# Modulation made directly as columns, batch 0 ahead of batch 1, and new orders of all engines up to the second unit

## The edit

- Each modulation vector is made as columns at once: the weights are the stationary side in blocks of 128 by 128, silu(c) is the moving side with two columns, and four blocks are added up in PSUM. That makes 16 matmuls for each vector, and no row, no copy of a row and no sum of parts. The gates are worked out in PSUM and in a small tile.
- Each group of 512 rows of x is loaded in two halves, and both groups of batch 0 are loaded ahead of the modulation weights.
- Batch 0's groups are normed, transposed and projected first. Batch 1's groups, the gate vectors (2 and 5) and vectors 3 and 4 come behind the first projections and scores of unit 0. GpSimd norms groups 1, 2 and 3 (before 1 and 3).
- The start is written out as far as the end of unit 1's slot, in new orders on all engines. h1_hi has a place of its own, by groups.

The diff, cut to its core:

```diff
-        (ROW_0, ROW_1, COLS_01, ROW_GA, ROW_GB, COLS_G, FIRST_K0, ROW_4, GATES, FIRST_K1, FIRST_Q1, FIRST_Q0, V_0, V_1,
-         SECOND_Q1, V_2, SECOND_K1, V_3, ROW_3, SECOND_K0, COLS_34) = range(21)
+        (COLS_01, FIRST_Q0, FIRST_K0, FIRST_K1, FIRST_Q1, V_3, COLS_G, SECOND_K1, COLS_34, V_1, SECOND_Q1, SECOND_K0,
+         SECOND_Q0, GATES, V_0, V_2, FIRST_Z1, THIRD_Q1, THIRD_K1, FIRST_O4, FIRST_O5, THIRD_K0, FIRST_Z0, FIRST_O6,
+         FIRST_O7, FIRST_O0, FIRST_O1, FIRST_O2, FIRST_O3) = range(29)
...
-            sp.dma_start(x_sb[:, 0], tiles(x_in, 0)).then_inc(x_loaded[0], 16)
+            load_x(0, x_sb[:, 0])
+            load_x(1, x_sb[:, 1])
             load_mod(0, wmod_a[:, 0])
             load_mod(1, wmod_a[:, 1])
-            sp.dma_start(x_sb[:, 1], tiles(x_in, 1)).then_inc(x_loaded[1], 16)
             load_head(wqk_raw[:, :, :, :].rearrange("p k c n -> p (k c n)"), 0, 0, wqk_loaded, 2)
-            sp.dma_start(x_b1[:, 0], tiles(x_in, NG)).then_inc(x_loaded[NG], 16)
             load_wv(0, 0)
-            sp.dma_start(x_b1[:, 1], tiles(x_in, NG + 1)).then_inc(x_loaded[NG + 1], 16)
+            load_x(2, x_b1[:, 0])
+            load_x(3, x_b1[:, 1])
             load_mod(2, wmod_b[:, 0])
             load_mod(5, wmod_b[:, 1])
             load_qk(1, 1)
+            load_head(wo_raw[:, :], 0, 3, wo_loaded)
             sp.dma_start(wr_raw[:, :, :], w_router).then_inc(small_loaded, 16)
             sp.dma_start(br[:, :], b_router).then_inc(small_loaded, 16)
             sp.dma_start(bsu[:, :, :], b_shared_up).then_inc(small_loaded, 16)
-            sp.wait_ge(bank_filled, ROW_GA + 1)
-            load_mod(4, wmod_b[:, 0])
-            sp.wait_ge(bank_filled, ROW_GB + 1)
-            load_mod(3, wmod_b[:, 1])
-
-            def store_h1(g):
+            load_wv(1, 2)
+            load_qk(2, 2)
+            sp.wait_ge(wmod_read, 2)
+            load_mod(3, wmod_b[:, 0])
+            sp.wait_ge(bank_filled, filled(COLS_G))
+            load_mod(4, wmod_b[:, 1])
...
             apply(1, x_sb[:, 1])
-            apply(3, x_b1[:, 1])
+            split_qk(0, None)
+            split_wv(0)
+            split_qk(1, filled(FIRST_Q1))
 
             pool.wait_ge(lnT_done, DC * NG)
             for g in range(NG):
                 for j in range(1, TPG):
                     nc.gpsimd.memset(turned[g][:, :, TPG * g + j, 0:j, :], 0.0).then_inc(turned_zeroed, 1)
-            split_wv(0)
-            for g in range(NG):
-                for dc in range(DC):
-                    pool.wait_ge(h1_hi_done, DC * g + dc + 1)
-                    lo = h1_lo[:, dc, g * W:(g + 1) * W]
-                    nc.gpsimd.tensor_tensor(lo, lo.bitcast(F32), h1_hi[:, dc, g * W:(g + 1) * W].bitcast(F32),
-                                            ALU.subtract).then_inc(h1_lo_done, 1)
-            split_qk(1, FIRST_Q0 + 1)
-            split_wv(1, V_3 + 1)
+            apply(2, x_b1[:, 0])
+            apply(3, x_b1[:, 1], (0, 1))
+            h1_rest(0, (0, 1))
+            apply(3, x_b1[:, 1], (2, 3))
+            h1_rest(0, (2, 3))
+            h1_rest(1, range(DC))
...
             stats(0, x_sb[:, 0])
-            dve.wait_ge(const_done, 1)
-            v.tensor_reduce(add_parts[:, :], ident[:, :].rearrange("p (j c) -> p c j", c=Q4)[:, 0:B, :], AX.X, ALU.add) \
-             .then_inc(parts_ready, 1)
             layer_norm_rstd(0)
-            copy_row(ROW_0, 0)
-            copy_row(ROW_1, 1)
             stats(1, x_sb[:, 1])
+            layer_norm_rstd(1)
             modulation_columns(COLS_01, 0)
-            layer_norm_rstd(1)
-            stats(2, x_b1[:, 0])
             start_lo(0, 0)
             start_hi(0, 1)
-            layer_norm_rstd(2)
             start_lo(0, 1)
+            start_hi(0, 3)
             start_lo(0, 2)
-            stats(3, x_b1[:, 1])
-            start_hi(0, 3)
             start_lo(0, 3)
-            copy_row(ROW_GA, 2)
             start_lo(1, 0)
-            layer_norm_rstd(3)
-            copy_row(ROW_GB, 3)
             start_hi(1, 1)
+            start_hi(1, 3)
             start_lo(1, 1)
             start_lo(1, 2)
-            gates(COLS_G)
-            start_hi(1, 3)
             start_lo(1, 3)
+            stats(2, x_b1[:, 0])
+            start_proj(FIRST_Q0, Q0)
+            layer_norm_rstd(2)
+            stats(3, x_b1[:, 1])
             start_proj(FIRST_K0, K0)
...
-            def mod_row(n, vec, w):
-
-                if n >= 4:
+            def mod_columns(n, half, vec, w):
+
+                if half == 0 and n >= 4:
                     free(n)
                 pe.wait_ge(wmod_loaded[vec], 16)
-                for k in range(DC):
-                    last = mm(ps_x[n % 4][Q4 * k:Q4 * (k + 1), :], sc_cols[:, k, :], w[:, k, :], start=True, stop=True)
-                last.then_inc(bank_filled, 1)
-
-            def mod_columns(n, first, copied):
-
-                if n >= 4:
-                    free(n)
-                pe.wait_ge(bank_emptied, copied + 1)
-                for k in range(2):
-                    for dc in range(DC):
-                        at = (k * DC + dc) * B
-                        last = mm(ps_x[n % 4][:, at:at + B], mod_rows[:, first + k, dc * P:(dc + 1) * P], add_parts[:, :],
-                                  start=True, stop=True)
-                last.then_inc(bank_filled, 1)
+                for dc in range(DC):
+                    at = (half * DC + dc) * B
+                    for k in range(DC):
+                        last = mm(ps_x[n % 4][:, at:at + B], w[:, k, dc * P:(dc + 1) * P], sc[:, k, :], start=(k == 0),
+                                  stop=(k == DC - 1))
+                last.then_inc(bank_filled if half else wmod_read, 1)
...
-            mod_row(ROW_0, 0, wmod_a[:, 0])
-            mod_row(ROW_1, 1, wmod_a[:, 1])
+            mod_columns(COLS_01, 0, 0, wmod_a[:, 0])
             start_transpose(0, (0,))
-            pe.wait_ge(parts_ready, 1)
-            mod_columns(COLS_01, 0, ROW_1)
+            mod_columns(COLS_01, 1, 1, wmod_a[:, 1])
             start_transpose(0, (1, 2, 3))
-            start_transpose(1, (0,))
-            mod_row(ROW_GA, 2, wmod_b[:, 0])
-            start_transpose(1, (1,))
-            mod_row(ROW_GB, 5, wmod_b[:, 1])
-            start_transpose(1, (2, 3))
-            start_transpose(2, (0,))
-            mod_columns(COLS_G, 2, ROW_GB)
-            start_transpose(2, (1, 2))
+            start_transpose(1, range(DC))
             pe.wait_ge(wqk_split, 1)
-            start_proj(FIRST_K0, 0, K0, 0)
-            start_transpose(2, (3,))
-            mod_row(ROW_4, 4, wmod_b[:, 0])
-            start_transpose(3, (0,))
+            start_proj(FIRST_Q0, 0, Q0, 0)
+            start_proj(FIRST_K0, 0, K0)
+            start_proj(FIRST_K1, 0, K1, 1)
+            start_proj(FIRST_Q1, 0, Q1)
+            start_v(3)
+            pe.wait_ge(bank_emptied, FIRST_Q1 + 1)
+            scores(0, 7)
+            scores(0, 6)
+            mod_columns(COLS_G, 0, 2, wmod_b[:, 0])
+            scores(0, 5)
+            scores(0, 4)
+            mod_columns(COLS_G, 1, 5, wmod_b[:, 1])
+            start_transpose(2, (0, 1))
+            pe.wait_ge(wqk_split, 2)
+            start_proj(SECOND_K1, 1, K1)
+            start_transpose(2, (2, 3))
+            first_scores(3)
+            mod_columns(COLS_34, 0, 3, wmod_b[:, 0])
+            start_v(1)
+            start_transpose(3, range(DC))
+            mod_columns(COLS_34, 1, 4, wmod_b[:, 1])
+            start_proj(SECOND_Q1, 1, Q1)
+            first_scores(2)
+            first_scores(1)
+            start_proj(SECOND_K0, 1, K0)
+            first_scores(0)
+            start_proj(SECOND_Q0, 1, Q0)
+            pe.wait_ge(bank_emptied, SECOND_K0 + 1)
+            scores(1, 7)
             free(GATES)
             pe.wait_ge(gates_ready, 1)
             nc.tensor.transpose(ps_x[GATES % 4][0:3 * B * DC, 0:P], gate_cols[:, :, :, :].rearrange("p v b c -> p (v b c)"),
                                 ident[:, :]).then_inc(bank_filled, 1)
-            start_transpose(3, (1, 2))
-            start_proj(FIRST_K1, 0, K1, 1)
-            start_transpose(3, (3,))
-            start_proj(FIRST_Q1, 0, Q1)
-            start_proj(FIRST_Q0, 0, Q0)
-            pe.wait_ge(bank_emptied, FIRST_Q1 + 1)
-            pe.wait_ge(ln_affine, DC * TG - 2)
-            scores(0, 7)
+            scores(1, 6)
             start_v(0)
-            pe.wait_ge(ln_affine, DC * TG)
-            scores(0, 6)
-            scores(0, 5)
-            start_v(1)
-            scores(0, 4)
-            pe.wait_ge(wqk_split, 2)
-            start_proj(SECOND_Q1, 1, Q1)
-            pe.wait_ge(bank_emptied, FIRST_Q0 + 1)
-            scores(0, 3)
             start_v(2)
-            scores(0, 2)
-            start_proj(SECOND_K1, 1, K1)
-            scores(0, 1)
-            scores(0, 0)
-            start_v(3)
-            mod_row(ROW_3, 3, wmod_b[:, 1])
-            start_proj(SECOND_K0, 1, K0)
```

(261 more changed lines are left out.)

148 lines of the change are left out of this document (64 added, 84 removed).

## The program it belongs to

```python
# x: (2, 1024, 512); 16 heads of 128; c: (2, 512); wmod: (512, 6 * 512)
mod = (silu(c) @ wmod).reshape(2, 6, 1, 512)
sa, ca, ga, sb, cb, gb = (mod[:, k] for k in range(6))
ga = (2 * (ga >= 0) - 1) * maximum(abs(ga), 0.25)      # gb the same
h = layernorm(x) * (1 + ca) + sa
x = x + ga * attention(h)      # causal, W_Q W_K W_V per head, then W_O
h = layernorm(x) * (1 + cb) + sb
x = x + gb * moe(h)            # 2 shared and 6 routed experts of hidden size 256
```

## Where the time went without the edit

| | |
|---|---|
| median of three runs | 1695.36 us (1693.03 to 1701.15) |
| the profiled execution | 1694.2 us, its span 1692.5 us |
| PE busy | 1663.9 us (98%) |
| DVE, POOL, ACT busy | 1046.7, 788.2, 658.6 us (62%, 47%, 39%) |
| mean DMA rate | 107 GB/s |
| PE busy in 0 to 50 us, from the sum of its windows | 32.7 us |
| granted TensorE clock, 17 to 25 us | 0.50 |
| PE waits for DVE hT_lo | 9.1 us in 2 waits, the longest 6.6 us |
| PE waits for POOL pT_lo, for ACT probs | 1.3 us, 1.3 us |

### One profiled run, no edit

One profiled execution on the slowest core, in us unless ns is written; L12 is line 12 of the kernel. 1 busy time (PEld: TensorE's weight loads), 2 busy tenths in 40 slices (PEclk: granted clock), 3 DMA queues, 4 the chain that ended last, 5 costly groups with the idle time before them and its releaser, 6 DMA issues.

```text
span 1692.5 us, 25998 instructions
## 1 busy us (share of the span) xinstructions
PE 1663.9 (98%) x8605; PEld 1427.8 (84%) x8605; DVE 1046.7 (62%) x1801; ACT 658.6 (39%) x1317; POOL 788.2 (47%) x582
## 2 busy tenths in 40 slices
PE   6999999999999999999999999999999999999998
PEld 4889888898888988889888888887778888888886
DVE  6576776867767678676766767668743333333345
ACT  4454444544445444554444544446531111111111
POOL 4465555655557555566555755549722120220200
PEclk7999999999999999999999999999999999999999
DMA  8664455444554567544555445546301110110002
GB/s 286 182 173 111 120 124 128 114 112 121 124 127 113 164 180 209 137 112 113 123 124 126 114 108 127 123 108 194 109 1 38 38 38 0 37 37 0 0 0 99
DMA packets 82290, 181.71 MB, mean 107 GB/s; under 512 B 18961, under 2 KB 18985, under 8 KB 81470
## 3 DMA queue, kind: packets, MB, share of 16 engines
q1 hardware_dynamic: 82238, 181.04, 39.6%
HBM read 69.81 MB, written 10.50 MB: 47 GB/s over the span
## 4 chain that ended last, share of the span: by engine, by line
PE 92%; POOL 4%; DVE 2%; DMA 1%; issue 1%; SPq 0%; ACT 0%; DVEq 0%; POOLq 0%
PE ps_x L1719 21%; PE ps_x L1720 20%; PE ps_x L1721 20%; PE ps_s L1795 11%; PE ps_s L1719 6%; PE ps_s L1721 6%; PE ps_s L1720 6%; POOL pT_lo L650 2%; DMA wmod_b<-w_mod 1%; PE ps_s L1758 0%; PE ps_x L1733 0%; POOL xb L667 0%; PE ps_x L1744 0%; POOL wqk_lo L622 0%; POOL w_gd_lo L713 0%
## 5 line engine op out<-in xcount | busy, mean ns | idle before, releaser
L650 POOL TENSOR_TENSOR pT_lo<-pT_lo,pT_hi 128x512 fp32r<-128x512 f32 (+2 forms) x320 | 368.6, 1186 | 288.5 <-ACT pT_hi L821 288.5
L815 ACT ACTIVATE probs<-ps_s,nmax 128x1024 f32<-128x1024 f32 (+7 forms) x256 | 189.6, 741 | 334.8 <-DVE nmax L1204 330.6
L1214 DVE STREAM_TRANSPOSE turned<-probs 128x1024 f32<-128x1024 f32 (+7 forms) x256 | 191.9, 764 | 21.5 <-ACT probs L815 20.4
L1719 PE MATMUL ps_x<-hT_hi,wqk_hi 128*128 128x512 f32 x512 | 200.5, 392 | 0.8 <-POOL wqk_lo L622 0.8
L1721 PE MATMUL ps_x<-hT_hi,wqk_lo 128*128 128x512 f32 x512 | 199.6, 390 | 0.0
L1720 PE MATMUL ps_x<-hT_lo,wqk_hi 128*128 128x512 f32 x512 | 199.5, 390 | 0.0
L1204 DVE TENSOR_REDUCE nmax<-ps_s 128x1 f32<-128x1024 f32 (+7 forms) x256 | 194.1, 758 | 8.7
L1228 DVE SCALAR_TENSOR_TENSOR acc<-ps_x,rinv,acc 128x512 f32<-128x512 f32 x256 | 178.4, 736 | 2.9 <-PE ps_x L1721 2.0
L821 ACT ACTIVATE pT_hi<-pT_lo 128x512 fp32r<-128x512 f32 (+2 forms) x320 | 159.9, 578 | 45.6 <-DMA pT_lo<-turned 45.5
L1477 DVE SCALAR_TENSOR_TENSOR hid<-ps_s,bgu,hid 128x512 f32<-128x512 f32 x48 | 36.0, 751 | 219.1 <-PE ps_s L1721 219.1
L1202 DVE TENSOR_TENSOR ps_s<-ps_s,causal 128x128 f32<-128x128 f32 x256 | 72.9, 285 | 144.7 <-PE ps_s L1795 140.7
(11 more groups left out here) (190 smaller groups left out, 4061.2 us busy)
## 6 DMA issues: line engine op xcount, KB each, us to landing
pT_lo<-turned SPq DMA_DIRECT2D x512, 128.0 KB, 2.3
pT_lo<-turned SPq DMA_DIRECT2D x512, 64.0 KB, 2.0
wqk_raw<-w_attn SPq DMA_DIRECT2D x32, 512.0 KB, 3.8
wf_land<-w_routed SPq DMA_DIRECT2D x6, 1538.0 KB
wv_raw<-w_attn SPq DMA_DIRECT2D x16, 512.0 KB, 4.8
wo_raw<-w_attn SPq DMA_DIRECT2D x32, 256.0 KB, 3.5
wmod_b<-w_mod SPq DMA_DIRECT2D x4, 1024.0 KB, 10.1
out<-F_b SPq DMA_DIRECT2D x3, 1024.0 KB, 4.3
```

The lines of the kernel that those rows point to most:

```text
L650: nc.gpsimd.tensor_tensor(p_part(pT_lo, g, part), p_part(pT_lo, g, part).bitcast(F32), p_part(pT_hi, g, part).bitcast(F32), ALU.subtract). ...
L815: nc_act.activation(probs_tile(i).rearrange("p (a n) -> p a n", n=n), score_tile(i), ACT.Exp, bias=nmax[:, i:i + 1], accum_out=rsum[:, par ...
L1214: v.transpose(turned[g][:, :, 0:i + 1, i % TPG, :].rearrange("p c j i -> p j c i"), probs_tile(i).rearrange("p (j c k) -> p j c k", c=4, k ...
L1719: mm(out, stat[0], mov[0], start=first, stop=False)
```

## Expected

TensorE was taken to bound the kernel, the start deciding: 18 us won less 15 us given back, net 3 us, and perhaps 3 to 4 us of waits removed, for 1689 us, 1680 to 1700 in 8 of 10.

## On the chip

The edit cost 0.58% of the run time.

| | before | after |
|---|---|---|
| median, 13 runs each | 1694.49 us (1692.42 to 1701.15) | 1702.77 us (1701.10 to 1713.69) |
| span of the profiled execution | 1692.5 us | 1699.8 us |
| PE busy | 1663.9 us | 1682.6 us |
| first scores of unit 0 start | 57.27 us | 47.85 us |

The 13 runs of the kernel before hold the three of the table ahead. The kernel became slower: the ratio of after to before is 1.0058, 95% interval 1.0046 to 1.0070. TensorE has less idle time than before (17.2 against 28.6 us of the span) and is busy for 18.7 us more.

A forecast was written before the change was run, and what follows sets the result against it.

The forecast's parts named there:

- priced a vector at 3.4 us: Direct modulation columns: 16 matmuls (32 records) per vector, 3.4 us at full clock, from 16 such records taking 1.69 us.
- TensorE bounds the kernel and the start decides: Whole kernel: TensorE busy 1663.9 of 1692.5 us, nearly all its losses ahead of 50 us, so the first real work's start counts.
- Columns of the first two vectors ready near 22.5 us: Start: modulation weights land near 12.1 and 14.8 us; with some half clock the first columns are there near 22.5 us.
- some half clock: First columns at the start: allowance for part of them at half clock, within the 22.5 us forecast.
- The fourth projection done near 39 us, 18 us earlier: First unit's start: eight chunks by 33 us, projections of twelve 0.23 us steps, the fourth ending near 39 us, 18 us earlier.
- 15 us given back behind it: Behind the fourth projection: four vectors as columns, 13.5 us in place of 2.7, and batch 1's eight transpose groups, 4 us.
- 3 to 4 us of waits taken away: Second unit, near 90 to 105 us: its hand-made order may remove some 3 to 4 us of waits for POOL and ACT.
- The rival that I named: Start: TensorE idle until 12 us, half clock through first columns and projections, 7 us more, new waits, 1701 us; slower given 0.10.
- net 3 us: Start and the work behind it: 18 us earlier less 15 us given back, a gain of 3 us.

## Looking back

### Why the prediction was wrong

I forecast 1689 us, 1680 to 1700. Measured were 1702.77 us against 1694.49 us.

The main cause: the modulation vectors made directly as columns, by matmuls of 128 by 128 weights and two moving columns. With the rows put back and all else of the change kept, the kernel took 1687.35 us, 15.4 us less than the changed kernel and 6.8 us less than the kernel before. So the direct columns cost 15.4 us, more than the rest of the change gained. Of these, 7.4 us are the half clock that goes with matmuls of two moving columns: with 64 moving columns, stretches of the same length and the same order, the kernel took 1695.35 us. The other 8.0 us are mostly TensorE time. The profiled executions of these two kernels, with 64 columns and with rows, both have a mean granted clock of 0.993; with the columns TensorE is busy for 10.3 us more (1676.0 against 1665.7 us) and idle for 4.7 us less. This size the forecast had seen: it priced a vector at 3.4 us and 3.63 us were measured, so that six vectors are 21.8 us, in place of six rows at 1.06 us and three sets of columns at 1.9 us, together 12.1 us, all at full clock.

Point by point:

- **TensorE bounds the kernel and the start decides: right in the main.** Behind 100 us TensorE is idle for 11.1 us in both kernels and its clock is 1.00 in both, so the difference arises ahead of that. But that nearly all that it loses lies ahead of 50 us was misread: of the 28.6 us of idle time before, 17.3 lie there and 11.1 behind 100 us. The change touches only the first.
- **Columns of the first two vectors ready near 22.5 us: too early, the first failed term.** The weights came as forecast, at 11.9 us (forecast 12.1). Then one vector took 6.96 us and the other 6.83 us, both at a granted clock of 0.50, and they were done at 26.4 us. I had allowed "some half clock"; there was nothing but half clock, and it stayed to 35.0 us, into the first projection.
- **The fourth projection done near 39 us, 18 us earlier: 44.98 us, 12.3 us earlier.** The direction was right, and TensorE's wait of 6.6 us for the first chunk of transposed h did go. Four projections of twelve 0.23 us steps are 11 us, so an end at 39 us needs a start near 28. They began at 33.1 us and took 11.9 us in one piece: the columns were 3.9 us late, and the transposes behind them ran at half clock too, from 26.3 to 33.1 us.
- **15 us given back behind it: 19.6 us, the second failed term.** The four later vectors and batch 1's transposes were counted at full clock. With 64 moving columns and the clock at 1.00 all through, the part behind the fourth projection took 14.6 us more than before (1649.8 against 1635.2 us), so the 15 us were well sized for a full clock. In the changed kernel the clock fell in the midst of it: busy time times the missing share of the clock in the windows 56 to 66 and 72 to 76 us (4 us at 0.87, 6 us at 0.52, 4 us at 0.57) gives 0.5 + 2.9 + 1.7 = 5.1 us.
- **3 to 4 us of waits taken away: 0.5 us, the third.** The waits of TensorE for ScalarE's probabilities, for GpSimd's low part of the transposed probabilities and for its low part of the projection weights were 1.3, 1.3 and 0.8 us, and are 1.3, 1.1 and 0.5 us. The hand-made order of the second unit hardly changed them.
- **The sum.** With the forecast's own 15 us, 15 + 5.1 - 0.5 - 12.3 = 7.3 us, which is the growth of the profiled span. Of the three terms that missed, the largest is the clock: it holds 6 us of the start and 5.1 us behind it.
- **The rival that I named happened in its first half.** It was half clock through the first columns and projections, 7 us more, and new waits in the mixed start, 1701 us in all. The half clock came and held the start back by 6 us, though nearly all of the projections ran at full clock. New waits did not come: TensorE is idle for 11.4 us less than before. What took their place, two falls of the clock in the middle of full work, stood in neither case, so that the rival's 1701 us lie close to the 1702.77 us measured is partly luck. I had given slower a chance of 0.10 and ended the range at 1700 us. The trace of before had already shown 0.50 right behind a stretch of short matmuls with gaps; the changed kernel had a longer idle gap ahead of its first columns and twice the records (64 in place of 32 for the first two vectors), so half clock there should have been the likeliest case and not the rival.

What of the gain was real: the order, with the other loads and the other shares of the engines that came with it. With rows, it is worth 6.8 us (0.9955, 0.9939 to 0.9972). The 6.5 us of the forecast, net 3 us and 3 to 4 us of waits, were meant for a kernel with direct columns, so that the two numbers meet is luck. With direct columns the new order is worth 19 us (1721.92 us with the direct columns alone put into the kernel before, against 1702.77 us). In the old order five of the six vectors stood ahead of the first scores, almost wholly at half clock; in the changed kernel four of six stand behind them.

The Trainium skill, "TensorE: Matmul & The Clock Gate", Part 1, says that a monitor sets the clock by how busy TensorE has lately been, and that idle time takes it back to half. The first fall of the changed kernel agrees: 3.84 us idle, and in it the clock went to 0.50. But with the gap filled by a longer warm-up the profile shows PE busy for 7.00 of 7.00 us between 17 and 24 us and the clock at 0.55. So a TensorE that the profile shows as busy can lose its clock, and here the measurement decides.

Left open: how the other 8.0 us split between the first stretch, mostly at half clock with either form, and plain matmul time (of the 5.6 us between the two profiled spans, 4.6 are there when the first scores start); and why the clock falls behind some two-column stretches and not behind others. In the run with rows 16 such records were followed by a fall at 53 us, in the kernel before by none at 85 us, and in the changed kernel the last vector, 3.63 us from 77.60 us on, by none up to 100 us.

### What to carry to other kernels

Price a run of tiny matmuls, each with a weight load of its own, twice: by its own time at full clock, and by what it does to the clock of the work behind it. A busy TensorE in the profile does not mean that the clock will be held; look at the granted clock in windows of 2 us and at the same instruction's time in two places. And when a change has two parts, as here an order worth 6.8 us and an operation that costs 15.4, run each alone before the whole is judged.

### What the runs showed of the hardware

- A float32 matmul of 128 by 128 weights and 2 moving columns takes 0.23 us at full clock, and with 64 moving columns 0.23 us too (3.63 and 3.68 us for 16). The 62 further columns cost 0.05 us in the whole stretch. One vector of two rows by a weight of 512 by 512 took 3.63 us in this form, and 1.06 us, with 1.0 us for its share of the adding up, as a row of 512 moving columns.
- The clock fell with no idle time at all ahead of it, at 17.8 us, when a warm-up of 40 matmuls filled the gap ahead of the first columns. From 13.59 us on the work had been two-column matmuls, but for four records of transposes.
- 64 moving columns in place of two kept the clock at 1.00 from 31.6 us on. They did not bring it back at once: behind the idle gap it stayed at 0.50 for some 20 us, in which TensorE was idle for only 1.0 us (busy 19.27 us from 11.3 to 31.6 us).
- In the first microseconds the records are slow although the granted clock is shown as 1.00: with the warm-up of 40 matmuls the windows have 11 warm-up records between 4 and 6 us and 20 between 8 and 10 us. So a clock shown as 1.00 ahead of its first change does not say that matmuls run at their full rate. My price of 0.44 us for 128 columns came from such records, and that is why the cost of 64 columns was expected too high.
